# A transformer loop with another order on two engines: scores ahead of the turns of P on TensorE, score maxima ahead of sums of squares and rotation on VectorE

### Which function is being tuned?

```python
def _layer(x, wqkv, qs, ksc, wo, lg, lb, w1, b1, w2, b2):
    b, n, _ = x.shape
    h = shift_token(x)
    qkv = h @ wqkv
    q, k, v = jnp.split(qkv, 3, axis=-1)
    q, k, v = (to_heads(q), to_heads(k), to_heads(v))   # 8 heads of 64
    q = l2norm(q) * qs
    k = l2norm(k) * ksc
    q, k = rotary_xpos(q, k)
    o = local_attention(q, k, v)          # window of 64, softmax over the scores
    o = o.transpose(0, 2, 1, 3).reshape(b, n, INNER)
    x = x + o @ wo
    h = shift_token(x)
    mu = h.mean(-1, keepdims=True)
    var = h.var(-1, keepdims=True)
    h = (h - mu) / jnp.sqrt(var + 1e-05) * lg + lb
    h = h @ w1 + b1
    a, g = jnp.split(h, 2, axis=-1)
    h = a * jax.nn.gelu(g, approximate=False)
    return x + h @ w2 + b2
...
for l in range(DEPTH):
    x = _layer(x, wqkv[l], ...)
```

### What does the change do?

On TensorE the scores of tile n-1 are now issued ahead of the turns of the scaled P of tile n-2. On VectorE the maxima of the scores of tile n-1, with the multiply that makes the exponentials' bias, are now issued ahead of the sums of squares and the rotation products of tile n. The instructions, their operands and their waits are the same; only their order on these two engines differs.

```diff
--- before.py
+++ after.py
@@ -999,13 +999,6 @@
                     wait(pe, c1_sb, k + 5, NV)
                     edge(pe, n, cT_ready, B + k)
                     turn(OB, lambda b: g["ctok"][:, k + B, :], 1, cT_ps)
-                k, there = tile_of(n, 2)
-                if there:
-                    for par in range(2):
-                        pe.wait_ge(pn_sb, 2 * k + par + 1)
-                        wait(pe, (qT_sb, kT_sb)[par], k + 2, NV)
-                        edge(pe, n, (xhT_sb, c2_sb)[par], (k - 2, k - 4)[par])
-                        turn((TA, TB)[par], lambda b: pa[:, par, b, :], 4, pT_ps)
                 k, there = tile_of(n, 1)
                 if there:
 
@@ -1021,6 +1014,13 @@
                             ins = nc.tensor.matmul(bank[:, SB[par], b * S:(b + 1) * S], qkT[rows, k % 2, b, :],
                                                    qkT[rows, k % 2, 4 + b, :], start=False, stop=(b == 3))
                     ins.then_inc(s_ps, 1)
+                k, there = tile_of(n, 2)
+                if there:
+                    for par in range(2):
+                        pe.wait_ge(pn_sb, 2 * k + par + 1)
+                        wait(pe, (qT_sb, kT_sb)[par], k + 2, NV)
+                        edge(pe, n, (xhT_sb, c2_sb)[par], (k - 2, k - 4)[par])
+                        turn((TA, TB)[par], lambda b: pa[:, par, b, :], 4, pT_ps)
                 k, there = tile_of(n, 3)
                 if there:
 
@@ -1170,6 +1170,17 @@
                     wait(dve, xhT_ps, k)
                     nc.vector.tensor_scalar(halves(xh[:]), c1[:, k % 2, 0:2, :], mv[:, 0:1], rstd[:], ALU.subtract,
                                             ALU.mult).then_inc(xh_sb, 1)
+                k, there = tile_of(n, 1)
+                if there:
+                    dve.wait_ge(s_ps, k + 1)
+                    for par in range(2):
+                        nc.vector.reduce_max(mx[:].rearrange("p (b w) -> p w b", w=2)[:, par],
+                                             bank[:, SB[par], :].rearrange("p (b s) -> p b s", b=4), X).then_inc(mx_sb, 1)
+                    dve.wait_ge(mx_sb, 2 * k + 2)
+                    dve.wait_ge(rnq_sb, k + 1)
+                    wait(dve, p_sb, 2 * k - 2)
+                    nc.vector.scalar_tensor_tensor(out=nb[:, k % 2, :], in0=mx[:], scalar=-1.0, in1=rn[:, k % 2, 0:8],
+                                                   op0=ALU.mult, op1=ALU.mult).then_inc(nb_sb, 1)
                 k, there = tile_of(n, 0)
                 if there:
                     dve.wait_ge(sq_sb, k + 1)
@@ -1187,17 +1198,6 @@
                     for lo, hi, fl in ((0, 32, 32), (32, 64, 0)):
                         nc.vector.tensor_tensor(both(t2)[:, :, :, lo:hi], src[:, :, :, fl:fl + 32], table(1, lo, hi),
                                                 ALU.mult).then_inc(t_sb, 1)
-                k, there = tile_of(n, 1)
-                if there:
-                    dve.wait_ge(s_ps, k + 1)
-                    for par in range(2):
-                        nc.vector.reduce_max(mx[:].rearrange("p (b w) -> p w b", w=2)[:, par],
-                                             bank[:, SB[par], :].rearrange("p (b s) -> p b s", b=4), X).then_inc(mx_sb, 1)
-                    dve.wait_ge(mx_sb, 2 * k + 2)
-                    dve.wait_ge(rnq_sb, k + 1)
-                    wait(dve, p_sb, 2 * k - 2)
-                    nc.vector.scalar_tensor_tensor(out=nb[:, k % 2, :], in0=mx[:], scalar=-1.0, in1=rn[:, k % 2, 0:8],
-                                                   op0=ALU.mult, op1=ALU.mult).then_inc(nb_sb, 1)
                 k3, there3 = tile_of(n, 3)
                 if there3:
                     dve.wait_ge(h_sb, k3 + 1)
```

### What did one profiled run look like?

The page is one execution under the profiler, slowest core; times in us unless marked ns, Lnnn a source line. Parts: engine busy times, 40 slices in busy tenths (PEclk is TensorE's granted clock), DMA queues, the critical chain, the costliest instruction groups (busy, mean ns, idle before and its releaser), DMA issues.

```text
span 790.4 us, 13629 instructions
## 1 busy us (share of the span) xinstructions
PE 660.2 (84%) x4296; PEld 478.1 (60%) x4297; DVE 462.6 (59%) x1012; ACT 397.7 (50%) x1067; POOL 383.7 (49%) x394
## 2 busy tenths in 40 slices
PE   6510399999599999998488899999999999999975
PEld 4410277787366666665255667766767766766664
DVE  3871033333133333321568888888888888888843
ACT  1100122323234444443266777788877777777771
POOL 1777100000252222100557777768777878877833
PEclk9655599999899999998789999999999999999987
DMA  7941423431110000000000000000000000000000
GB/s 261 430 185 47 133 74 101 113 85 62 40 32 15 13 13 14 7 0 2 0 1 1 1 1 2 2 2 1 1 2 2 1 4 8 5 9 8 5 7 18
DMA packets 21949, 33.71 MB, mean 43 GB/s; under 512 B 2949, under 2 KB 16821, under 8 KB 21249
## 3 DMA queue, kind: packets, MB, share of 16 engines
q1 hardware_dynamic: 14464, 26.37, 9.7%
q0 software_dynamic: 2048, 3.96, 1.7%
q10 hardware_dynamic: 5376, 2.62, 1.1%
HBM read 24.79 MB, written 8.39 MB: 42 GB/s over the span
## 4 chain that ended last, share of the span: by engine, by line
PE 21%; DVE 18%; issue 8%; ACT 4%; POOL 2%; DVEq 0%; POOLq 0%; ACTq 0%
PE bank L1061 5%; DVE t L1188 5%; DVE ss L1177 4%; PE bank L993 3%; PE bank L1078 3%; PE bank L974 3%; PE bank L966 3%; PE bank L1071 3%; DVE pa L1164 2%; DVE xh L1171 2%; DVE qkT L1154 2%; DVE t L1186 2%; ACT sq L1089 2%; ACT pa L1133 1%; POOL kn L1258 1%
## 5 line engine op out<-in xcount | busy, mean ns | idle before, releaser
L1133 ACT ACTIVATE pa<-bank,nb,rn 128x128 f32<-128x128 f32 x256 | 113.3, 461 | 26.5 <-DVE nb L1199 26.5
L737 POOL DMA_INDIRECT gy<-ybuf,gidx x32 | 32.4, 1011 | 138.9 <-SPq L722 128.4
L1252 POOL TENSOR_TENSOR rn<-ss,nhalf 128x8 f32<-128x8 f32 x32 | 52.8, 1649 | 66.0 <-DVE ss L1179 64.5
L573 PE MATMUL bank<-xsT,w 128*128 128x384 f32 (+1 forms) x256 | 79.5, 448 | 1.9 <-DMA w<-in_w 1.9
L661 DVE TENSOR_TENSOR h<-sg,bank 128x384 f32<-128x384 f32 (+1 forms) x64 | 31.2, 488 | 76.8 <-ACT sg L618 76.8
L618 ACT ACTIVATE sg<-bank 128x384 f32<-128x384 f32 (+1 forms) x64 | 28.0, 438 | 84.2 <-PE bank L573 82.5
L1061 PE MATMUL bank<-xhT,w 128*128 128x128 f32 x384 | 51.7, 285 | 19.6 <-DVE t L1188 15.3
L993 PE MATMUL bank<-wqkv,cT 128*128 128x512 f32 x128 | 65.1, 634 | 2.9 <-PEq L722 2.9
L804 ACT ACTIVATE ge<-bank 128x512 f32<-128x512 f32 x48 | 28.7, 597 | 75.7 <-PE bank L848 75.7
L772 DVE SCALAR_TENSOR_TENSOR hseq<-ge,selw,bank 128x512 f32<-128x512 f32 x32 | 23.9, 747 | 68.0 <-ACT ge L804 68.0
L1061 PEld LDWEIGHTS bank<-xhT,w 128*128 128x128 f32 x384 | 46.3, 195 | 26.4 <-issue 24.9
(11 more groups left out here) (157 smaller groups left out, 1591.2 us busy)
## 6 DMA issues: line engine op xcount, KB each, us to landing
w<-in_w SPq DMA_DIRECT2D x8, 512.0 KB, 3.6
xbuf<-zero SPq DMA_DIRECT2D x4, 640.0 KB, 10.4
xs<-xbuf SPq DMA_DIRECT2D x8, 320.0 KB, 4.1
wg<-in_wg SPq DMA_DIRECT2D x1, 2304.0 KB
wu<-in_wu SPq DMA_DIRECT2D x1, 2304.0 KB
wd<-in_wd SPq DMA_DIRECT2D x1, 2304.0 KB
w<-in_w SPq DMA_DIRECT2D x8, 256.0 KB, 3.4
wqkv<-in_wqkv SPq DMA_DIRECT2D x1, 1536.0 KB
```

The source lines that it names most:

```text
L573: ins = nc.tensor.matmul(bank[:, 2 * (u % 2) + j, 0:HALF[k]], w12[:, p, j * FF + f * 128:j * FF + (f + 1) * 128], xsT[:, p, starts[k]:star ...
L1133: ins = nc.scalar.activation(pa[:, par, b, :], bank[:, SB[par], b * S:(b + 1) * S], ACT.Exp, bias=nb[:, k % 2, h:h + 1], scale=rn[:, k % 2 ...
L1252: nc.gpsimd.tensor_tensor(rn[:, k % 2, 8:16], ss[:, k % 2, 8:16], g["nhalf"][:].to_broadcast([128, 8]), ALU.pow).then_inc(rnk_sb, 1)
```

### How fast was the old version?

| what | value |
|---|---|
| time, median of 3 runs | 789.62 us (789.25 to 791.88) |
| the profiled execution's own time | 792.18 us |
| span of the profiled execution | 790.4 us |
| TensorE matmul busy | 660.2 us (84%) |
| VectorE busy | 462.6 us (59%) |
| ScalarE busy | 397.7 us (50%) |
| GpSimd busy | 383.7 us (49%) |
| 500 to 540 us of the span: TensorE / VectorE / ScalarE / GpSimd busy | 37.69 / 34.37 / 31.35 / 29.10 of 40 us |
| granted TensorE clock in that stretch | 1.00 |
| the maxima of the scores (mx), 64 instructions | from 393.1 to 757.2 us of the span |

### What did the forecast say?

The prediction took the loop of turns between TensorE and VectorE, closed by t, as the bound; 53 us in full steps plus 4 us in partly filled ones made 57 us more, 847 us, range 828 to 862.

### Did it help?

The edit cost 10.3% of the run time.

The kernel with the new order takes 871.84 us (median of 4 runs, 866.99 to 873.12) against 789.43 us before (4 runs by now): the ratio is 1.1026, with a 95% interval of 1.0976 to 1.1076. It is 82 us slower; the forecast was 57 us slower, 847 us, and 871.84 lies above its range.

The account below looks back on a forecast made before the run.

Parts of the forecast that it names:

- t closes the step: VectorE's rotation products t release W1 on TensorE, so TensorE and VectorE take turns on one loop, 11.6 to 12.1 us.
- the maxima lay beside it: VectorE's score maxima and multiply ran during W1, beside the loop; the new order puts their 1.39 us ahead of t.
- the chain of waits: From t through W1, turns of q and k, VectorE's copies, scaling of P, xh, sums of squares, to t again.
- the sum: 28 full steps at about 1.9 us and three partly filled at 1.4: 53 + 4 = 57 us more.
- The wait for the scores: On VectorE after xh: with scores first on TensorE, they end about 0.66 us after xh.
- The size of a step at full clock: An even step grows by about 2.05 us, from 11.58 to 13.6; an odd one, 12.13 before, by 1.5 to 2.0.
- lateness round the Gelu: In odd steps, about half a microsecond that the longer step can hide, so they grow by only 1.5 to 2.0 us.
- TensorE itself loses no work: On TensorE the new order costs no work and saves a short wait at most.
- The steps in which the pipeline fills: At the pipeline's start, three partly filled steps grow by 1.4 us each, 4 us together.

### Why the prediction had the direction and fell short by a third

**The main cause of the outcome.** VectorE's score maxima were moved from beside the loop into it. Before, they ran on VectorE while TensorE did W1; now they stand ahead of the rotation products t, for which W1 waits, together with a wait for the scores, and everything behind W1 comes later in every step. At a granted clock of 1.00 most steps take 13.4 to 14.1 us where they took 11.6 to 12.1 us. This makes the loop 61 us longer: with three matmuls added in TensorE's wait ahead of W1, so that its clock held in every full step, the loop's copies of q and k spanned 428.7 us against 367.6 us before. The other 21 us of the 82 are TensorE's clock, which falls to the lower level in about half of the steps because of the long wait that the first cause makes: the loop spans 450.0 us without the added matmuls. With the order on TensorE changed alone the kernel took 789.11 us, no different from before; with the order on VectorE changed alone it took 946.49 us.

**That t closes the step, and that the maxima lay beside it: right.** The forecast read this from the chain of waits. W1 waits for t in the trace after too, 2.4 to 3.1 us long in the full steps where it waited 0.4 to 1.2 us. One link was read too simply: in an even step before, what released the sums of squares was ScalarE's squares of Q and K, done at 505.80, and not the normalised input of W1, done at 505.78; the 0.02 us between them changed nothing in the sum. The maxima and the multiply, forecast at 1.39 us, take 1.41 us at their new place (from 504.83 to 506.24).

**The wait for the scores: right in size.** VectorE was forecast to wait 0.66 us for the scores, from TensorE's order before with the turns of P taken away from ahead of them. It waits 0.62 us. Steps come in two kinds in turn: even ones, 11.58 us before, and odd ones, 12.13 us before, in which GpSimd does the Gelu product. With this wait put in and the maxima left behind t, an even step took 12.17 us, and an odd one 12.17 us too. In the whole change an odd step whose scaling of P is slowed has no such wait, as the scores are there by the time xh is done.

**The size of a step at full clock: right for even steps, right by luck for odd ones.** An even step was forecast at 13.6 us and takes 13.52 us. An odd one was forecast to grow by 1.5 to 2.0 us, because it would lose half a microsecond of lateness round the Gelu. With TensorE kept busy by the added matmuls it takes 14.07 us against 12.13, and grows by 1.94 us, as much as an even one: so the lateness was not lost; it moved. Before, the Gelu product on GpSimd met the normalised input of W1 (xh) on VectorE, which took 1.02 us in odd steps and 0.34 us in even ones. Now it meets the scaling of P, which takes 2.51 us in odd steps and 1.38 us in even ones, while xh takes 0.48 us and 0.34 us. The Trainium skill, page "SBUF — State Buffer", section "Who interferes with whom", says that a VectorE instruction with two SBUF inputs contends with a GpSimd instruction that reads SBUF. The scaling of P is of that kind, and the trace agrees where the Gelu product began first: the two scalings take 1.22 and 1.29 us, and 0.69 us without it. Where a scaling began first, by 0.14 us in an odd step before, it kept its 0.69 us, and the GpSimd instruction took 1.42 us instead of 0.99. That the overlap is the cause was read from the times, not tested by itself.

**The step that failed: the sum left out the clock.** The forecast had W1 start some 2 us later in each step and held that TensorE itself loses no work. So every duration behind W1 was taken over from the trace before, where the granted clock was 1.00 in all full steps, and the sum has no term for slower matmuls. But in this kernel the clock followed what TensorE did. After a wait of 3.00 us W1 began at the full 2.4 GHz, then the clock went to 1.2 GHz for 3.2 us of unbroken work; in the next step the twelve matmuls of W1 took 2.90 us where they take 1.58 us at full clock. Steps in which the clock fell last 14.9 to 16.4 us, and 14 of the 27 full steps are such (mean granted clock 0.78 to 0.89). With three extra matmuls, 2.2 us in all, put into the wait, all full steps ran at 1.00, and the time fell from 871.84 to 851.48 us. The Trainium skill, page "TensorE: Matmul & The Clock Gate", section "What's actually happening", says that the throttled clock is the default state and activity releases it. The trace agrees, as the same kernel with the same order holds 1.00 in every full step or drops to 0.51 in parts of some, by whether TensorE has work in that wait.

**The steps in which the pipeline fills: too small.** The start of the pipeline was forecast at 4 us more, as three partly filled steps. The four steps ahead of the full ones lasted 47.4 us before, 56.5 us after and 57.4 us with the added matmuls, 9 to 10 us more. The granted clock is 0.74 to 0.92 in them after and 0.77 to 1.00 before, so part of this is the clock too; how much was not measured.

**The sum.** Forecast: 53 us in 28 full steps and 4 us at the start, 57 us. Measured: 51 us in 27 full steps at full clock (319.6 us before, 370.7 us with TensorE kept busy), about 10 us at the start, and 21 us of clock, 82 us. With the clock held the kernel took 851 us, inside the forecast's range of 828 to 862; the missing term is what put it outside. The 21 us are a net figure: with the clock held, 13 full steps have both scalings of P slowed beside the Gelu product, without the added matmuls 6.

**What stays open.** Of two waits of 2.46 us each, one was followed by a W1 at the lower clock and the other by one at full clock; and after a wait of 3.12 us one whole step, 14.13 us long, ran at 1.00. So the length of the single wait does not decide it, and what does was not found. VectorE's scaling of P and GpSimd's Gelu product were not pulled apart in a run, and the maxima were not put into the loop without their wait.

### What carries over to other kernels?

An instruction that is off the loop is not free to stand anywhere in its engine's queue: before it is moved ahead of another, see whether that other is what the next engine waits for. When two engines take turns, longer work on one is longer idleness on TensorE, and the price of that need not be only the idle time, as the 21 us here show: work out a second case with the matmuls behind the wait at the lower clock, and look at the granted clock in each step, not at its mean. An order on one engine that changes nothing by itself can still be worth much next to another: scores ahead of the turns of P on TensorE gave nothing alone and 75 us together with the new order on VectorE.

### What did the runs show of the hardware that had not been expected?

One wait of TensorE in a step was enough to bring its clock down in about half of the steps, though TensorE worked nearly without a gap for the rest of the step: in the full steps with waits of 2.4 to 3.1 us ahead of W1, the mean granted clock was 1.00 in 13 and 0.78 to 0.89 in 14. With the order changed on VectorE alone, where the waits were 3.8 us, it was 0.80 to 0.90 in every full step. In the kernel before, with waits of 0.4 to 1.2 us at the same place, it was 1.00 in every full step. In the step that was cut at the fall, the clock came down 1.3 us after TensorE had taken up work again, so some of the matmuls that ran slow stood behind others that had run at full speed.
